# Down products of two expert layers with the weights held and the tokens streamed, token weights applied to the activations, and layer norms in two groups

## Chip, cores and metric

One core of a Trainium2 chip runs the whole program. The metric is the time of one execution on the device in microseconds; lower is better.

## The reference

A small vision tower works on 32 images of 17 tokens (544 tokens, 256 features). Four blocks follow one another, each a layer norm with a mixer and a layer norm with a feed-forward part. The change acts on the feed-forward parts of blocks 1 and 2, two mixtures of experts that compute every expert for every token, and on the layer norms.

```python
def _L1_ffn_ref(x, W1, b1, W2, b2, Wr, br):          # 8 experts, hidden size 1024
    scores = jax.nn.relu(jnp.einsum('bsd,de->bse', x, Wr) + br)
    _, topk_idx = jax.lax.top_k(scores, K)                       # K = 2
    mask = jnp.sum(jax.nn.one_hot(topk_idx, E, dtype=scores.dtype), axis=-2)
    masked = jnp.where(mask > 0, scores, -jnp.inf)
    router_weight = jax.nn.softmax(masked, axis=-1) * mask
    h = jax.nn.relu(jnp.einsum('bsd,edh->ebsh', x, W1) + b1[:, None, None, :])
    y = jnp.einsum('ebsh,ehd->ebsd', h, W2) + b2[:, None, None, :]
    return jnp.einsum('bse,ebsd->bsd', router_weight, y)
def _L2_ffn_ref(x, gate_w, w1, w2, w3):              # 4 live experts, hidden size 1408
    ...
    h = jax.nn.silu(jnp.einsum('td,edh->teh', xf, w1)) * jnp.einsum('td,edh->teh', xf, w3)
    y = jnp.einsum('teh,ehd->ted', h, w2)
    return jnp.einsum('te,ted->td', cw, y)           # cw: two weights per token, else 0
...
h = h + _L1_ffn_ref(_layernorm(h), ...)
h = h + _L2_attn_ref(_layernorm(h), ...)
h = h + _L2_ffn_ref(_layernorm(h), ...)
```

## The kernel before

Tokens lie in 5 tiles of 119 (the last 68) rows for norms and residual, and transposed in two halves of 272 columns for the up products. Each expert stage runs over chunks of 128 hidden units, 64 in the first stage and 44 in the second; every float32 product is made of three fp32r products of a high and a low part. For a chunk, TensorE makes the up products, ScalarE and VectorE turn them into activations and split these in two parts, and a few chunks later (LAG1, LAG2) TensorE makes the down product: activations of a token tile are held, 256 weight columns are streamed, and the sum of one expert grows in PSUM. After the last chunk of an expert VectorE multiplies its sum by the token weights and adds it to the residual. ScalarE makes the high part of each weight chunk, GpSimd the low part, ahead of use. A layer norm takes statistics of each tile on VectorE, one power on GpSimd for all five tiles, then a normalisation per tile on VectorE, and TensorE transposes the result.

Of the kernel before, what the change touches and what calls it, by code (L numbers as in the profile page):

```python
# [17 lines left out]
D = 256  # L18
# [4 lines left out]
TILES = -(-BATCH // GROUP)  # L23
ROWS = GROUP * SEQ
# [21 lines left out]
LAG1, LAG2 = 3, 2  # L46
# [68 lines left out]
def build(nc, dram, out, stop=99):  # L115
    CONST, const_np = constants()
    ctx = ExitStack()
    with ctx:
# [110 lines left out]
        (act_f2, sil), end = carve(flat_in, 0, [(3, HALF), (3, HALF)])  # L229
        assert end <= KD * 8 * 128  # L230
        (hi1, h1), end = carve(BCR, 0, [(RING1, W1C), (SLOTS1 * 2, TOK)])
        assert end <= HEAD
# [7 lines left out]
        rwT = w_out[:, :, :].rearrange("p a b -> p (a b)")[:, 0:TOK]  # L240

# [67 lines left out]
        SUMS = ["f0", "m", "a3"]  # L309
# [5 lines left out]
        def down1_over(engine, q):  # L315

            if q % F1C == F1C - 1:
                engine.wait_ge(sem("f1_y"), TILES * (q // F1C + 1))
            else:
                engine.wait_ge(sem("f1_dn"), q + 1 - (q + 1) // F1C)  # L320

        def down2_over(engine, q):

            if q % F2C == F2C - 1:
                engine.wait_ge(sem("f2_y"), TILES * (q // F2C + 1))
            else:
                engine.wait_ge(sem("f2_dn"), q + 1 - (q + 1) // F2C)
# [5 lines left out]
        def _(sp):  # L333
            loads = {}

            def load(dst, name, s, src=None):
                loads[s] = loads.get(s, 0) + 16
                sp.dma_start(dst, dram[name] if src is None else src).then_inc(sem(s), 16)

# [29 lines left out]
            if stop >= 4:  # L369
# [3 lines left out]
                for g in range(C1 // LOADED):  # L373
                    q = LOADED * g
                    if q >= RING1:

                        down1_over(sp, q - RING1 + LOADED - 1)
                    load(raw1[:, q % RING1:q % RING1 + LOADED, :].rearrange("p a b -> p (a b)"), None,
                         f"ld_g{g % 4}", dram["ws_1"][g])
                    if g == 7 and stop >= 5:  # L380

                        for name, dst in (("w_dq", w_dq), ("w_dkv", w_dkv), ("w_uq", w_uq), ("w_uk", w_uk),
                                          ("w_uv", w_uv), ("w_o2", w_o2)):
                            load(dst, name, "ld_a2")
            if stop >= 6:
                for g in range(C2 // LOADED):
                    q = LOADED * g
                    if g == 0:
                        sp.wait_ge(sem("f1_y"), TILES * E1)
# [6 lines left out]
                    if q >= RING2:  # L396
# [3 lines left out]
                         f"ld_g{g % 3}", dram["ws_2"][g])  # L400
            if stop < 8:
# [13 lines left out]
        def _(pe):  # L415
# [213 lines left out]
            def acc(i):  # L629

                return PS[:N[i], ACC + i // 2, D * (i % 2):D * (i % 2) + D]

            if stop >= 4:
# [21 lines left out]
                def down1(C):  # L655

                    e, c = C // F1C, C % F1C
                    pe.wait_ge(sem("f1_h"), C + 1)
                    w = [v[:, C % RING1, KD * 128:W1C] for v in (hi1, lo1)]
                    for i in range(TILES):  # L660
                        if c == 0 and e >= 1 and i % 2 == 0:
                            pe.wait_ge(sem("f1_acc"), TILES * (e - 1) + min(i + 2, TILES))
                        for a, b in PARTS:
                            last = nc.tensor.matmul(acc(i), h1[:, 2 * (C % SLOTS1) + a, T0[i]:T0[i] + N[i]], w[b],  # L664
                                                    start=c == 0 and i % 2 == 0 and a == b == HI,
                                                    stop=c == F1C - 1 and a == LO, skip_group_check=True)
                        if c == F1C - 1:
                            last.then_inc(sem("f1_y"), 1)
                        elif i == TILES - 1:
                            last.then_inc(sem("f1_dn"), 1)  # L670

                def bias1(n):

                    if n < 2:
                        pe.wait_ge(sem("f1_rw"), 1)
                        if n == 1:
                            pe.wait_ge(sem("f1_rwT_sb"), 1)
                        for i in range(4) if n == 0 else range(4, TILES):
                            last = nc.tensor.transpose(PS[0:E1, 7, 128 * (i % 4):128 * (i % 4) + N[i]],
                                                       rw[:N[i], i, :], ident[:N[i], :N[i]])  # L680
                        last.then_inc(sem("f1_rwT"), 1)
                        return
                    pe.wait_ge(sem("f1_rwT_sb"), 2)
                    if n >= 3:
                        pe.wait_ge(sem("f1_bh"), 2 * (n - 2))
                    for i in range(2 * (n - 2), min(2 * (n - 1), TILES)):
                        last = mm(PS[:N[i], 7, D * (i % 2):D * (i % 2) + D], rwT[0:E1, T0[i]:T0[i] + N[i]], w_b2[0:E1, :])
                    last.then_inc(sem("f1_bias"), 1)
# [102 lines left out]
            if stop >= 6:  # L791
# [24 lines left out]
                def down2(C):  # L816

                    e, c = C // F2C, C % F2C
                    pe.wait_ge(sem("f2_h"), 2 * (C + 1))
                    w = [v[:, C % RING2, 2 * KD * 128:W2C] for v in (hi2, lo2)]  # L820
                    for i in range(TILES):
                        if c == 0 and e >= 1 and i % 2 == 0:
                            pe.wait_ge(sem("f2_acc"), TILES * (e - 1) + min(i + 2, TILES))
                        for a, b in PARTS:
                            last = nc.tensor.matmul(acc(i), h2[:, 2 * (C % SLOTS2) + a, T0[i]:T0[i] + N[i]], w[b],  # L825
                                                    start=c == 0 and i % 2 == 0 and a == b == HI,
                                                    stop=c == F2C - 1 and a == LO, skip_group_check=True)
                        if c == F2C - 1:
                            last.then_inc(sem("f2_y"), 1)
                        elif i == TILES - 1:  # L830
                            last.then_inc(sem("f2_dn"), 1)
# [3 lines left out]
                for C in range(C2 + LAG2):  # L835
                    if C < C2:
                        up2(C, 0)
                        up2(C, 1)
                    if C >= LAG2:
                        down2(C - LAG2)  # L840

# [101 lines left out]
        def _(pool):  # L943
# [95 lines left out]
            if stop >= 6:  # L1039

                for q in range(C2):
                    if q == 2:
                        rstd_of("n2f")
# [30 lines left out]
        def _(act):  # L1074
# [144 lines left out]
            if stop >= 4:  # L1219
# [12 lines left out]
                for C in range(C1):  # L1232
                    e, c = C // F1C, C % F1C
                    act.wait_ge(sem("f1_z"), C + 1)
                    if C >= 3:
                        act.wait_ge(sem("f1_h"), C - 2)
                    if C >= SLOTS1:
                        down1_over(act, C - SLOTS1)
                    b = 2 * (C % 2)
                    A(halves(act_f1[:, C % 3, :]), both(b), ACT.Relu, bias=w_b1[:, e, c:c + 1])  # L1240
                    A(halves(h1[:, 2 * (C % SLOTS1) + HI, :]), both(b), ACT.Relu, bias=w_b1[:, e, c:c + 1])\  # L1241
                        .then_inc(sem("f1_f"), 1)
                    if C + PREP1 < C1:
                        high1(C + PREP1)
                    if C == 1:
                        act.wait_ge(sem("moe_d"), 1)
                        A(rt5[:ROWS, :, 2], rt5[:ROWS, :, 2], ACT.Exp).then_inc(sem("moe_e"), 1)
# [60 lines left out]
            if stop >= 6:  # L1308
# [7 lines left out]
                def high_g(u):  # L1316

                    C, s = u // 2, u % 2
                    act.wait_ge(sem("f2_g"), u + 1)
                    if C >= SLOTS2 and s == 0:  # L1320
                        down2_over(act, C - SLOTS2)
                    A(half(h2[:, 2 * (C % SLOTS2) + HI, :], s), act_f2[:, u % 3, :], ACT.Copy).then_inc(sem("f2_hi"), 1)
# [7 lines left out]
                for u in range(2 * C2):  # L1330
# [4 lines left out]
                    if u >= 1:  # L1335
                        high_g(u - 1)
                    if u % 2 == 0 and u // 2 + PREP2 < C2:
                        high2(u // 2 + PREP2)
                high_g(2 * C2 - 1)
# [31 lines left out]
        def _(dve):  # L1371
# [9 lines left out]
            def norm_stats(L, i, src, ready=None):  # L1381
# [6 lines left out]
                if i >= 2:  # L1388
                    dve.wait_ge(sem("norm_bn"), nth(L, i - 2))
                    ins = V.bn_aggr(mv[:N[i - 2], i - 2, :], st[:N[i - 2], i - 2, :])  # L1390
                    if i == TILES + 1:
                        link(ins)

            def norm(L, src, dst, ready=None):
# [3 lines left out]
                V.tensor_scalar(var[:ROWS, :], mv[:ROWS, :, 1], 1e-5, None, ALU.add).then_inc(sem("norm_var"), 1)  # L1398
                dve.wait_ge(sem("norm_rstd"), NORMS.index(L) + 1)
                for i in range(TILES):  # L1400
                    V.tensor_scalar(dst[:N[i], i, :], src[:N[i], i, :], mv[:N[i], i, 0:1], rstd[:N[i], i:i + 1],  # L1401
                                    ALU.subtract, ALU.mult).then_inc(sem("norm_xn"), 1)

            def top2(vals, rank, m, r, tmp, v2, sels, picks=range(2)):

                P, g, n = vals.shape
                for k in picks:
# [6 lines left out]
                    if k == 0:  # L1414
                        link(V.tensor_scalar(tmp, sels[0], -1.0, 1.0, ALU.mult, ALU.add))
                        link(V.tensor_tensor(v2, vals, tmp, ALU.mult))
                        link(V.tensor_tensor(v2, v2, sels[0], ALU.subtract))

# [207 lines left out]
            if stop >= 4:  # L1626
# [10 lines left out]
                def weights1():  # L1637
# [8 lines left out]
                    V.tensor_tensor(rw[R], rtmp[R], rv2[R], ALU.add).then_inc(sem("f1_rw"), 1)  # L1646

                def split1(C):

                    dve.wait_ge(sem("f1_f"), C + 1)  # L1650
# [392 lines left out]
```

## Time and profile before

| | |
|---|---|
| median of 3 runs | 960.75 us (958.24 to 961.14) |
| profiled execution | 960.45 us, its span 958.6 us |
| TensorE busy, of the span | 792.6 us (83%), 6276 matmuls |
| VectorE / ScalarE / GpSimd busy | 480.1 / 370.2 / 333.3 us |
| mean granted TensorE clock | 0.899 of full speed |
| chain that ended last | TensorE 68%, VectorE 14%, GpSimd 9% |
| first expert stage's down products (L664) | 279.8 to 487.4 us of the span |
| second expert stage's down products (L825) | 655.3 to 863.9 us |

The chain that ended last is followed back from the last instruction, at each step to what released it; its rows give a start, a length and the number of instructions. An engine that is busy for much of the span sets the time only where the chain runs through it. L417 is the line of a helper that issues most matmuls, so one line stands for many products there.

### The profile page before, as it was taken

The page shows a single profiled execution, that of the slowest core. Times are in us where ns is not written, and L with a number is a line of the kernel's source. Part 1 is how long each engine was busy: PE and PEld are TensorE (multiplying, and loading weights), DVE is VectorE, ACT ScalarE, POOL GpSimd, SP SyncE. Part 2 cuts the span into 40 slices and gives each one's busy share as a digit, 9 for nine tenths or more (in the row PEclk, how much of TensorE's full clock was granted, in tenths as well). Part 3 has the DMA queues.
Part 4 walks back from the last instruction along what each step waited for, and adds up shares of the span by engine and source line. Part 5 has one row for each costly group of instructions (what it writes and reads, how often), then busy time and mean ns, then how long its engine had stood idle before and what let it go on. Part 6 is the DMA issues. An engine that isn't in the chain of part 4 may idle for free.

```text
span 958.6 us, 15487 instructions
## 1 busy us (share of the span) xinstructions
PE 792.6 (83%) x6276; PEld 694.5 (72%) x6276; DVE 480.1 (50%) x954; ACT 370.2 (39%) x718; POOL 333.3 (35%) x290
## 2 busy tenths in 40 slices
PE   5775577987699999999947788857999999997646
PEld 3543255655499999999945477647999999996434
DVE  0254459976453222322356455437565555634774
ACT  0121229732144555555420465423444444431220
POOL 0510010994323443343105454335333333301440
PEclk9775788998879999999979999968999999997757
DMA  9400040000002152221040000010123112100000
GB/s 374 145 0 1 1 175 1 1 0 1 0 1 69 64 210 88 89 89 44 2 197 1 1 1 1 2 49 1 67 75 124 67 67 76 58 1 1 3 3 24
DMA packets 9950, 52.10 MB, mean 54 GB/s; under 512 B 2246, under 2 KB 3224, under 8 KB 5784
## 3 DMA queue, kind: packets, MB, share of 16 engines
q1 hardware_dynamic: 9880, 51.12, 14.5%
q8 instruction: 50, 0.82, 0.3%
q14 instruction: 20, 0.16, 0.1%
HBM read 50.56 MB, written 0.56 MB: 53 GB/s over the span
## 4 chain that ended last, share of the span: by engine, by line
PE 68%; DVE 14%; POOL 9%; issue 4%; ACT 4%; DMA 1%; POOLq 0%; SPq 0%; ACTq 0%; DVEq 0%
PE PS L417 45%; PE PS L664 12%; PE PS L825 8%; POOL bc L1000 3%; POOL bc L999 2%; DVE bc L1719 2%; DVE xn L1401 1%; PE PS L427 1%; DMA bc<-w_tok_dram 1%; POOL rstd L955 1%; POOL bc L1030 1%; PE PS L602 1%; DVE st L1387 1%; DVE bc L1735 1%; DVE misc L1738 1%
## 5 line engine op out<-in xcount | busy, mean ns | idle before, releaser
L417 PE MATMUL PS<-bc 32*32 32x68 f32 (+11 forms) x1686 | 138.4, 322 | 49.6 <-DVE bc L1909 14.6
L417 PEld LDWEIGHTS PS<-bc 17*32 17x32 f32 (+8 forms) x1686 | 95.6, 148 | 83.9 <-DVE bc L1909 16.3
L417 PE MATMUL PS<-bc_r 128*128 128x272 f32 x704 | 138.1, 294 | 5.9 <-DVE w_in L1804 5.4
L1010 POOL TENSOR_TENSOR ring_r<-ring,bc_r 128x512 fp32r<-128x512 f32 x64 | 84.0, 1315 | 150.5 <-ACT bc_r L1225 150.5
L1047 POOL TENSOR_TENSOR ring_r<-ring,bc_r 128x768 fp32r<-128x768 f32 x44 | 81.1, 1845 | 137.3 <-ACT bc_r L1314 137.3
L664 PE MATMUL PS<-bc_r 128*119 128x256 f32 (+1 forms) x640 | 123.3, 281 | 0.0
L417 PEld LDWEIGHTS PS<-bc_r 128*128 128x128 f32 x704 | 113.3, 193 | 6.2 <-POOL ring_r L1047 5.6
L1651 DVE TENSOR_TENSOR bc_r<-w_in,bc_r 128x544 fp32r<-128x544 f32 x64 | 46.5, 726 | 139.9 <-ACT bc_r L1241 139.9
L417 PE MATMUL PS<-bc_r,ring_r 128*128 128x272 f32 x352 | 103.5, 294 | 0.0
L417 PE MATMUL PS<-ring_r,bc_r 128*128 128x272 f32 x512 | 101.7, 294 | 0.6 <-issue 0.6
L664 PEld LDWEIGHTS PS<-bc_r 128*119 128x119 f32 (+1 forms) x640 | 94.4, 173 | 0.0
L664 PE MATMUL PS<-ring_r,bc_r 128*119 128x256 f32 (+1 forms) x320 | 89.8, 280 | 0.0
L1804 DVE TENSOR_TENSOR w_in<-w_in,PS 128x272 f32<-128x272 f32 x88 | 38.5, 437 | 95.2 <-ACT w_in L1334 95.2
L1240 ACT ACTIVATE w_in<-PS,w_b 128x544 f32<-128x544 f32 x64 | 45.7, 715 | 103.6 <-PE PS L417 103.6
L825 PE MATMUL PS<-bc_r 128*119 128x256 f32 (+1 forms) x440 | 84.4, 280 | 0.0
L417 PEld LDWEIGHTS PS<-ring_r,bc_r 128*128 128x128 f32 x512 | 82.1, 194 | 1.8 <-issue 1.7
L1334 ACT ACTIVATE w_in<-PS 128x272 f32<-128x272 f32 x88 | 35.0, 398 | 114.9 <-PE PS L417 112.7
L417 PE MATMUL PS<-bc,misc 128*128 128x272 f32 x256 | 69.0, 419 | 11.7 <-POOL bc L1000 9.6
L417 PE MATMUL PS<-ring_r 128*128 128x272 f32 x256 | 74.8, 292 | 0.0
L955 POOL TENSOR_TENSOR rstd<-var,cst 119x5 f32<-119x5 f32 x9 | 10.5, 1172 | 182.8 <-DVE var L1398 182.8
L1811 DVE TENSOR_TENSOR bc_r<-w_in,bc_r 128x272 fp32r<-128x272 f32 x88 | 74.0, 841 | 0.1
L417 PEld LDWEIGHTS PS<-bc,misc 128*128 128x128 f32 x256 | 49.1, 200 | 31.4 <-DVE bc L1611 11.2
(260 smaller groups left out, 1456.5 us busy)
## 6 DMA issues: line engine op xcount, KB each, us to landing
ring<-ws_dram SPq DMA_DIRECT2D x11, 1536.0 KB, 6.7
ring<-ws_dram SPq DMA_DIRECT2D x16, 1024.0 KB, 4.9
bc<-w_cat_dram SPq DMA_DIRECT2D x1, 3080.0 KB, 16.7
bc<-w_o_dram SPq DMA_DIRECT2D x2, 1024.0 KB, 14.5
ring<-w_all_dram SPq DMA_DIRECT2D x8, 256.0 KB, 5.3
bc<-patches_dram SPq DMA_DIRECT2D x1, 1632.0 KB
w_in<-w_in_dram SPq DMA_DIRECT2D x1, 1024.0 KB, 5.0
cst<-consts_dram SPq DMA_DIRECT2D x1, 843.5 KB, 4.3
```

What stands on the lines that cost most here:

```text
L417: return nc.tensor.matmul(dst, lhsT, rhs, start=start, stop=stop)
L664: last = nc.tensor.matmul(acc(i), h1[:, 2 * (C % SLOTS1) + a, T0[i]:T0[i] + N[i]], w[b], start=c == 0 and i % 2 == 0 and a == b == HI, sto ...
L825: last = nc.tensor.matmul(acc(i), h2[:, 2 * (C % SLOTS2) + a, T0[i]:T0[i] + N[i]], w[b], start=c == 0 and i % 2 == 0 and a == b == HI, sto ...
L955: nc.gpsimd.tensor_tensor(rstd[:ROWS, :], var[:ROWS, :], bc(const("mhalf")[:ROWS, :], [ROWS, TILES]), ALU.pow).then_inc(sem("norm_rstd"), 1)
L1000: ins = nc.gpsimd.tensor_tensor(now(t), now(t), b_t(t), ALU.add)
L1010: nc.gpsimd.tensor_tensor(lo1[:, q % RING1, :], raw1[:, q % RING1, :], as_f32(hi1[:, q % RING1, :]), ALU.subtract).then_inc(sem("w_lo"), 1)
L1047: nc.gpsimd.tensor_tensor(lo2[:, q % RING2, :], raw2[:, q % RING2, :], as_f32(hi2[:, q % RING2, :]), ALU.subtract).then_inc(sem("w_lo"), 1)
L1240: A(halves(act_f1[:, C % 3, :]), both(b), ACT.Relu, bias=w_b1[:, e, c:c + 1])
L1334: A(sil[:, u % 3, :], PS[:, 2 * (u % 2), 0:HALF], ACT.Silu).then_inc(sem("f2_s"), 1)
L1651: V.tensor_tensor(h1[:, 2 * (C % SLOTS1) + LO, :], act_f1[:, C % 3, :], as_f32(h1[:, 2 * (C % SLOTS1) + HI, :]), ALU.subtract).then_inc(se ...
L1804: V.tensor_tensor(act_f2[:, u % 3, :], sil[:, u % 3, :], PS[:, 2 * (u % 2) + 1, 0:HALF], ALU.mult).then_inc(sem("f2_g"), 1)
L1811: V.tensor_tensor(half(h2[:, 2 * (C % SLOTS2) + LO, :], s), act_f2[:, u % 3, :], as_f32(half(h2[:, 2 * (C % SLOTS2) + HI, :], s)), ALU.sub ...
```

## The change

The down product of a chunk now holds blocks of the down weights (128 by 128) and streams the activations in halves of 272 tokens: 2 halves, 2 blocks, 3 part products are 12 matmuls, where it was 5 tiles by 3 parts. Its result is transposed (features by tokens), so the token weight has to be applied ahead: the router's weights are transposed, written to DRAM, and read back spread over 128 partitions, one row of 544 per expert, and VectorE multiplies each chunk's activations by its expert's row before the split. One PSUM sum then runs over all chunks of all experts; in the first stage it starts with the bias product. At the end ScalarE takes the sum to SBUF, TensorE transposes it back tile by tile, and VectorE adds it to the residual. ScalarE makes the high part of the first stage's activations by a copy behind the multiplication, where a second Relu from PSUM did. LAG1 grows from 3 to 4. VectorE works out the whole router before it begins on activations. The power of every layer norm is made in two groups, tiles 0 to 2 and tiles 3 to 4, and GpSimd makes the powers ahead of its weight splits, which wait for the end of the norm.

```diff
+EARLY = 3
-LAG1, LAG2 = 3, 2
+LAG1, LAG2 = 4, 2
...
+            def spread_weights(E, stage, rows):
+                row = nc.dram_tensor(f"weight_row_{stage}", (E, TOK), F32).ap()
+                sp.dma_start(row, rwT[0:E, :]).then_inc(sem("st_row"), 16)
+                sp.wait_ge(sem("st_row"), 16 * stage)
+                for e in range(E):
+                    load(rows[e], None, "ld_rw" if e else "ld_rw0", bc(row[e:e + 1, :], [128, TOK]))
...
+            def weights_T(E, stage):
+                pe.wait_ge(sem("moe_rw"), stage)
+                for i in range(TILES):
+                    last = nc.tensor.transpose(PS[0:E, 7 - i // 4, 128 * (i % 4):128 * (i % 4) + N[i]], rw[:N[i], i, 0:E],
+                                               ident[:N[i], :N[i]])
+                last.then_inc(sem("moe_rwT"), 1)
+                pe.wait_ge(sem("moe_rwT_sb"), stage)
+            def back_T(stage):
+                for i in range(TILES):
+                    pe.wait_ge(sem("moe_ev"), 2 * stage - (1 if T0[i] + N[i] <= HALF else 0))
+                    for dd in range(KD):
+                        last = nc.tensor.transpose(PS[:N[i], i, 128 * dd:128 * dd + 128], xT[:, dd, T0[i]:T0[i] + N[i]], ident)
+                    last.then_inc(sem("sum_ps"), 1)
...
                 def down1(C):
-                    for i in range(TILES):
-                        if c == 0 and e >= 1 and i % 2 == 0:
-                            pe.wait_ge(sem("f1_acc"), TILES * (e - 1) + min(i + 2, TILES))
-                        for a, b in PARTS:
-                            last = nc.tensor.matmul(acc(i), h1[:, 2 * (C % SLOTS1) + a, T0[i]:T0[i] + N[i]], w[b],
-                                                    start=c == 0 and i % 2 == 0 and a == b == HI,
-                                                    stop=c == F1C - 1 and a == LO, skip_group_check=True)
+                    for s in range(2):
+                        for dd in range(KD):
+                            for a, b in PARTS:
+                                last = mm(sums(dd, s), w[b][:, 128 * dd:128 * dd + 128],
+                                          half(h1[:, 2 * (C % SLOTS1) + a, :], s), False, C == C1 - 1 and a == LO)
...
                     if C < C1:
                         up1(C)
+                    if C == LAG1:
+                        weights_T(E1, 1)
+                        for dd in range(KD):
+                            for s in range(2):
+                                mm(sums(dd, s), w_b2[0:E1, 128 * dd:128 * dd + 128], half(rwT[0:E1, :], s), True, False)
                     if C >= LAG1:
                         down1(C - LAG1)
-                    if 4 <= C <= 8:
-                        bias1(C - 4)
+                back_T(1)
...
             def rstd_of(L):
-                pool.wait_ge(sem("norm_var"), NORMS.index(L) + 1)
-                nc.gpsimd.tensor_tensor(rstd[:ROWS, :], var[:ROWS, :], bc(const("mhalf")[:ROWS, :], [ROWS, TILES]),
-                                        ALU.pow).then_inc(sem("norm_rstd"), 1)
+                for z, (a, b) in enumerate(((0, EARLY), (EARLY, TILES))):
+                    pool.wait_ge(sem("norm_var"), 2 * NORMS.index(L) + z + 1)
+                    nc.gpsimd.tensor_tensor(rstd[:ROWS, a:b], var[:ROWS, a:b], bc(const("mhalf")[:ROWS, :], [ROWS, b - a]),
+                                            ALU.pow).then_inc(sem("norm_rstd"), 1)
...
+                rstd_of("n1f")
+                pool.wait_ge(sem("norm_xn"), nth("n1f", TILES - 1))
                 for q in range(C1):
-                    if q == 3:
-                        rstd_of("n1f")
                     pool.wait_ge(sem("w_hi"), q + 1)
...
+                for C in range(C1 + 2):
+                    if C < C1:
+                        act.wait_ge(sem("f1_z"), C + 1)
+                        if C >= 3:
+                            act.wait_ge(sem("moe_h"), C - 2)
+                        A(halves(act_f1[:, C % 3, :]), both(2 * (C % 2)), ACT.Relu,
+                          bias=w_b1[:, C // F1C, C % F1C:C % F1C + 1]).then_inc(sem("f1_f"), 1)
...
+                    if C >= 2:
+                        q = C - 2
+                        act.wait_ge(sem("moe_v"), q + 1)
...
+                        A(h1[:, 2 * (q % SLOTS1) + HI, :], act_f1[:, q % 3, :], ACT.Copy).then_inc(sem("moe_hi"), 1)
...
+                def scale2(u):
...
+                    V.tensor_tensor(act_f2[:, u % 4, :], act_f2[:, u % 4, :], half(rwb2[C // F2C], s), ALU.mult)\
+                        .then_inc(sem("moe_v"), 1)
...
+                soft_gate()
+                for k in range(2):
+                    top2(lg, const("rank8")[R, 0:E2], m, rt5[R, :, 3], rtmp[R, :, 0:E2], rv2[R, :, 0:E2], sels, [k])
+                    prod2(k)
+                weights2()
+                prod2(2)
+                prod2(3)
+                weights_row(E2, 2)
+                for u in range(1, 2 * C2 + 2):
+                    if 4 <= u < 2 * C2:
+                        prod2(u)
+                    if u <= 2 * C2:
+                        scale2(u - 1)
+                    if u >= 2:
+                        split2(u - 2)
+                add_out("f2", list(range(TILES)), "n3")
```

The first stage has a like scale1, one multiplication of 544 columns a chunk, and the second stage's down2 is changed as down1 is. In the second stage ScalarE makes the high part of a half chunk three half chunks behind its Silu (it was one), and the ring of activations has four places where it had three.

## Rows read from the trace of the kernel before

**Rows 1.** Chain that ended last: start us, length us, engine, buffer, line, instructions.

```profile
339.70 1.76 PE PS L664 x15
...
724.87 1.76 PE PS L825 x15
726.63 3.02 PE PS L417 x24
```

**Rows 2.** Busy time by engine in the second expert stage; durations of its split (L1811).

```profile
672.00:860.00 188.00, 188.00 (x1534) 188.00 (x1533) 101.94 (x174) 82.71 (x195) 66.62 (x36) 1.00 0.19 68
...
L1811 DVE TENSOR_TENSOR bc_r<-w_in,bc_r x88: 427/436/1387, 650.3 to 860.3; 128x272 fp32r<-128x272 f32 x88
```

**Rows 3.** Chain that ended last, at the norm ahead of the first expert stage.

```profile
253.07 3.71 POOL ring_r L1010 x3
256.79 1.15 POOL rstd L955
257.94 0.03 issue
257.96 3.91 DVE xn L1401 x3
```

More of the change, by code:

```diff
@@ L228, in build @@
         assert end <= KD * 8 * 128
-        (act_f2, sil), end = carve(flat_in, 0, [(3, HALF), (3, HALF)])
+        (act_f2, sil), end = carve(flat_in, 0, [(4, HALF), (3, HALF)])
         assert end <= KD * 8 * 128
         (hi1, h1), end = carve(BCR, 0, [(RING1, W1C), (SLOTS1 * 2, TOK)])
+        assert end <= HEAD
+        (rwb1,), end = carve(BC, end, [(E1, TOK)])
         assert end <= HEAD
@@ L240, in build @@
         rwT = w_out[:, :, :].rearrange("p a b -> p (a b)")[:, 0:TOK]
+        xn_flat = xn[:, :, :].rearrange("p a b -> p (a b)")
+        rwb2 = [xn_flat[:, 0:TOK], xn_flat[:, TOK:2 * TOK], xT[:, 0, :], xT[:, 1, :]]
         (w_dq, w_dkv, w_uq, w_uk, w_uv, w_o2), end = carve(
@@ L307, in nth_T @@
             return TILES * FED.index(L) + i + 1
-        SUMS = ["f0", "m", "a3"]
+        SUMS = ["f0", "m", "f1", "f2", "a3"]
         def nth_sum(L, i=0):
@@ L315, in down1_over, with sums @@
         def down1_over(engine, q):
[L317 to L320, printed above, removed]
+            engine.wait_ge(sem("moe_dn"), q + 1)
         def down2_over(engine, q):
[L324 to L327, printed above, removed]
+            engine.wait_ge(sem("moe_dn"), C1 - 1 + q + 1)
+        def sums(dd, s):
+            return PS[:, ACC + 2 * s + dd, 0:HALF]
         block = ctx.enter_context(nc.Block())
@@ L379, in _ @@
                          f"ld_g{g % 4}", dram["ws_1"][g])
+                    if g == RING1 // LOADED - 1:
+                        sp.wait_ge(sem("moe_rwT_sb"), 1)
+                        spread_weights(E1, 1, [rwb1[:, e, :] for e in range(E1)])
                     if g == 7 and stop >= 5:
@@ L388, in _ @@
                     if g == 0:
-                        sp.wait_ge(sem("f1_y"), TILES * E1)
+                        sp.wait_ge(sem("moe_y"), 2)
                     if g == RING2 // LOADED and stop >= 7:
@@ L400, in _ @@
                          f"ld_g{g % 3}", dram["ws_2"][g])
+                    if g == RING2 // LOADED - 1:
+                        sp.wait_ge(sem("moe_rwT_sb"), 2)
+                        spread_weights(E2, 2, rwb2)
             if stop < 8:
@@ L672, in bias1 @@
[L672 to L688, printed above, removed]
+                    for s in range(2):
[3 more added lines that the diff above has]
+                                          half(h1[:, 2 * (C % SLOTS1) + a, :], s), False, C == C1 - 1 and a == LO)
+                        if C == C1 - 1:
+                            last.then_inc(sem("moe_y"), 1)
@@ L690, in _ @@
+                    if C < C1 - 1:
+                        last.then_inc(sem("moe_dn"), 1)
                 pe.wait_ge(sem("moe_x"), 1)
@@ L816, in down2 @@
                 def down2(C):
-                    e, c = C // F2C, C % F2C
-                    pe.wait_ge(sem("f2_h"), 2 * (C + 1))
+                    pe.wait_ge(sem("moe_h"), C1 + 2 * (C + 1))
                     w = [v[:, C % RING2, 2 * KD * 128:W2C] for v in (hi2, lo2)]
[L821 to L831, printed above, removed]
+                    for s in range(2):
+                        for dd in range(KD):
+                            for a, b in PARTS:
+                                last = mm(sums(dd, s), w[b][:, 128 * dd:128 * dd + 128],
+                                          half(h2[:, 2 * (C % SLOTS2) + a, :], s), C == 0 and a == b, C == C2 - 1 and a == LO)
+                        if C == C2 - 1:
+                            last.then_inc(sem("moe_y"), 1)
+                    if C < C2 - 1:
+                        last.then_inc(sem("moe_dn"), 1)
                 pe.wait_ge(sem("moe_x"), 2)
@@ L838, in _ @@
                         up2(C, 1)
+                    if C == LAG2:
+                        weights_T(E2, 2)
                     if C >= LAG2:
                         down2(C - LAG2)
+                back_T(2)
             if stop >= 7:
@@ L1039, in _ @@
             if stop >= 6:
+                rstd_of("n2f")
+                pool.wait_ge(sem("norm_xn"), nth("n2f", TILES - 1))
                 for q in range(C2):
-                    if q == 2:
-                        rstd_of("n2f")
                     if q == 6 and stop >= 7:
@@ L1231, in _ @@
                 act.wait_ge(sem("ld_f1"), 96)
[L1232 to L1242, printed above, removed]
+                for C in range(C1 + 2):
[5 more added lines that the diff above has]
+                          bias=w_b1[:, C // F1C, C % F1C:C % F1C + 1]).then_inc(sem("f1_f"), 1)
+                    if C == 0:
+                        act.wait_ge(sem("moe_d"), 1)
+                        A(rt5[:ROWS, :, 2], rt5[:ROWS, :, 2], ACT.Exp).then_inc(sem("moe_e"), 1)
+                    if C >= 2:
+                        q = C - 2
+                        act.wait_ge(sem("moe_v"), q + 1)
+                        if q >= SLOTS1:
+                            down1_over(act, q - SLOTS1)
+                        A(h1[:, 2 * (q % SLOTS1) + HI, :], act_f1[:, q % 3, :], ACT.Copy).then_inc(sem("moe_hi"), 1)
                     if C + PREP1 < C1:
                         high1(C + PREP1)
-                    if C == 1:
-                        act.wait_ge(sem("moe_d"), 1)
-                        A(rt5[:ROWS, :, 2], rt5[:ROWS, :, 2], ACT.Exp).then_inc(sem("moe_e"), 1)
+                for s in range(2):
+                    act.wait_ge(sem("moe_y"), s + 1)
+                    A(xT[:, :, HALF * s:HALF * (s + 1)], both(ACC + 2 * s), ACT.Copy).then_inc(sem("moe_ev"), 1)
             if stop >= 5:
@@ L1334, in _ @@
                     A(sil[:, u % 3, :], PS[:, 2 * (u % 2), 0:HALF], ACT.Silu).then_inc(sem("f2_s"), 1)
-                    if u >= 1:
-                        high_g(u - 1)
+                    if u >= 3:
+                        high_g(u - 3)
                     if u % 2 == 0 and u // 2 + PREP2 < C2:
                         high2(u // 2 + PREP2)
-                high_g(2 * C2 - 1)
+                for u in range(2 * C2 - 3, 2 * C2):
+                    high_g(u)
+                for s in range(2):
+                    act.wait_ge(sem("moe_y"), 2 + s + 1)
+                    A(xT[:, :, HALF * s:HALF * (s + 1)], both(ACC + 2 * s), ACT.Copy).then_inc(sem("moe_ev"), 1)
             if stop >= 7:
@@ L1390, in norm_stats @@
                     ins = V.bn_aggr(mv[:N[i - 2], i - 2, :], st[:N[i - 2], i - 2, :])
-                    if i == TILES + 1:
+                    if i - 1 in (EARLY, TILES):
                         link(ins)
+                        a, b = (0, EARLY) if i - 1 == EARLY else (EARLY, TILES)
+                        V.tensor_scalar(var[:ROWS, a:b], mv[:ROWS, a:b, 1], 1e-5, None, ALU.add).then_inc(sem("norm_var"), 1)
             def norm(L, src, dst, ready=None):
@@ L1417, in top2, with weights_row @@
                         link(V.tensor_tensor(v2, v2, sels[0], ALU.subtract))
+            def weights_row(E, stage):
+                dve.wait_ge(sem("moe_rwT"), stage)
+                V.tensor_copy(rwT[0:E, 0:4 * ROWS].rearrange("p (a b) -> p a b", a=4), four(PS[0:E, 7, :], ROWS))
+                V.tensor_copy(rwT[0:E, T0[4]:T0[4] + N[4]], PS[0:E, 6, 0:N[4]]).then_inc(sem("moe_rwT_sb"), 1)
             def split_x(L, parts, ready):
@@ L1645, in weights1, with scale1 @@
                     link(V.tensor_tensor(rv2[R], sels[1], w3d(rt5[R, :, 5]), ALU.mult))
-                    V.tensor_tensor(rw[R], rtmp[R], rv2[R], ALU.add).then_inc(sem("f1_rw"), 1)
+                    V.tensor_tensor(rw[R], rtmp[R], rv2[R], ALU.add).then_inc(sem("moe_rw"), 1)
+                def scale1(C):
+                    dve.wait_ge(sem("f1_f"), C + 1)
+                    if C == 0:
+                        dve.wait_ge(sem("ld_rw0"), 16)
+                    if C == F1C:
+                        dve.wait_ge(sem("ld_rw"), 16 * (E1 - 1))
+                    V.tensor_tensor(act_f1[:, C % 3, :], act_f1[:, C % 3, :], rwb1[:, C // F1C, :], ALU.mult)\
+                        .then_inc(sem("moe_v"), 1)
@@ L1648, in split1 @@
                 def split1(C):
-                    dve.wait_ge(sem("f1_f"), C + 1)
+                    dve.wait_ge(sem("moe_hi"), C + 1)
                     V.tensor_tensor(h1[:, 2 * (C % SLOTS1) + LO, :], act_f1[:, C % 3, :],
-                                    as_f32(h1[:, 2 * (C % SLOTS1) + HI, :]), ALU.subtract).then_inc(sem("f1_h"), 1)
-                def acc1(e):
-                    for i in range(TILES):
-                        n = e * TILES + i
-                        dve.wait_ge(sem("f1_y"), e * TILES + min(2 * (i // 2) + 2, TILES))
-                        if e >= 1 and i == 0:
-                            dve.wait_ge(sem("f1_acc"), n)
-                        V.scalar_tensor_tensor(h[:N[i], i, :], PS[:N[i], ACC + i // 2, D * (i % 2):D * (i % 2) + D],
-                                               rw[:N[i], i, e:e + 1], h[:N[i], i, :], ALU.mult, ALU.add)\
-                            .then_inc(sem("f1_acc"), 1)
-                        if e == E1 - 1:
-                            norm_stats("n2", i, h, ("f1_acc", n))
@@ L1666, in bias1 @@
-                def bias1(n):
-                    if n < 2:
-                        dve.wait_ge(sem("f1_rwT"), n + 1)
-                        if n == 0:
-                            V.tensor_copy(rwT[0:E1, 0:4 * ROWS].rearrange("p (a b) -> p a b", a=4),
-                                          four(PS[0:E1, 7, :], ROWS)).then_inc(sem("f1_rwT_sb"), 1)
-                        else:
-                            V.tensor_copy(rwT[0:E1, T0[4]:T0[4] + N[4]], PS[0:E1, 7, 0:N[4]]).then_inc(sem("f1_rwT_sb"), 1)
-                        return
-                    dve.wait_ge(sem("f1_bias"), n - 1)
-                    for i in range(2 * (n - 2), min(2 * (n - 1), TILES)):
-                        V.tensor_tensor(h[:N[i], i, :], PS[:N[i], 7, D * (i % 2):D * (i % 2) + D], h[:N[i], i, :], ALU.add)\
-                            .then_inc(sem("f1_bh"), 1)
@@ L1681, in _ @@
-                top2(rsc[R], const("rank8")[R, :], m, rt5[R, :, 3], rtmp[R], rv2[R], sels, [0])
-                for C in range(C1 + LAG1):
-                    if C < C1:
-                        split1(C)
-                    if C == 0:
-                        top2(rsc[R], const("rank8")[R, :], m, rt5[R, :, 3], rtmp[R], rv2[R], sels, [1])
-                        V.tensor_tensor(rt5[R, :, 2], m[1], m[0], ALU.subtract).then_inc(sem("moe_d"), 1)
-                    if C == 2:
-                        weights1()
-                    if 4 <= C <= 8:
-                        bias1(C - 4)
-                    if C == 9:
-                        dve.wait_ge(sem("f1_bh"), TILES)
-                    if C >= LAG1 and (C - LAG1) % F1C == F1C - 1:
-                        acc1((C - LAG1) // F1C)
@@ L1696, in _ @@
-                norm("n2", h, xn, ("f1_acc", E1 * TILES))
+                                    as_f32(h1[:, 2 * (C % SLOTS1) + HI, :]), ALU.subtract).then_inc(sem("moe_h"), 1)
+                top2(rsc[R], const("rank8")[R, :], m, rt5[R, :, 3], rtmp[R], rv2[R], sels)
+                V.tensor_tensor(rt5[R, :, 2], m[1], m[0], ALU.subtract).then_inc(sem("moe_d"), 1)
+                weights1()
+                weights_row(E1, 1)
+                for C in range(C1 + 1):
+                    if C < C1:
+                        scale1(C)
+                    if C >= 1:
+                        split1(C - 1)
@@ L1699, in _ @@
+                add_out("f1", list(range(TILES)), "n2")
             if stop >= 5:
@@ L1805, in prod2 @@
+                    V.tensor_tensor(act_f2[:, u % 4, :], sil[:, u % 3, :], PS[:, 2 * (u % 2) + 1, 0:HALF],
                                     ALU.mult).then_inc(sem("f2_g"), 1)
+                def scale2(u):
+                    C, s = u // 2, u % 2
+                    dve.wait_ge(sem("f2_g"), u + 1)
+                    if u == 0:
+                        dve.wait_ge(sem("ld_rw0"), 32)
+                    if u == 2 * F2C:
+                        dve.wait_ge(sem("ld_rw"), 16 * (E1 + E2 - 2))
+                    V.tensor_tensor(act_f2[:, u % 4, :], act_f2[:, u % 4, :], half(rwb2[C // F2C], s), ALU.mult)\
+                        .then_inc(sem("moe_v"), 1)
@@ L1815, in acc2 @@
-                def acc2(e):
-                    for i in range(TILES):
-                        n = e * TILES + i
-                        dve.wait_ge(sem("f2_y"), e * TILES + min(2 * (i // 2) + 2, TILES))
-                        if e >= 1 and i == 0:
-                            dve.wait_ge(sem("f2_acc"), n)
-                        V.scalar_tensor_tensor(h[:N[i], i, :], PS[:N[i], ACC + i // 2, D * (i % 2):D * (i % 2) + D],
-                                               rw[:N[i], i, e:e + 1], h[:N[i], i, :], ALU.mult, ALU.add)\
-                            .then_inc(sem("f2_acc"), 1)
-                        if e == E2 - 1:
-                            norm_stats("n3", i, h, ("f2_acc", n))
@@ L1827, in _ @@
-                for C in range(C2 + LAG2):
-                    if C < C2:
-                        for s in range(2):
-                            prod2(2 * C + s)
-                            if 2 * C + s >= 1:
-                                split2(2 * C + s - 1)
-                    if C == C2:
-                        split2(2 * C2 - 1)
-                    if C == 0:
-                        soft_gate()
-                    if C in (1, 2):
-                        top2(lg, const("rank8")[R, 0:E2], m, rt5[R, :, 3], rtmp[R, :, 0:E2], rv2[R, :, 0:E2], sels, [C - 1])
-                    if C == 3:
-                        weights2()
-                    if C >= LAG2 and (C - LAG2) % F2C == F2C - 1:
-                        acc2((C - LAG2) // F2C)
@@ L1843, in _ @@
-                dve.wait_ge(sem("f2_acc"), TILES * E2)
-                norm("n3", h, xn)
+                        .then_inc(sem("moe_h"), 1)
+                soft_gate()
[13 more added lines that the diff above has]
+                        split2(u - 2)
```

29 lines of the change are left out of this document (10 added, 19 removed).

## Prediction

> In both expert stages TensorE sets the pace. For each chunk of hidden units the old down product is 15 matmuls in 1.76 us, in the first stage and in the second; 24 matmuls of the second stage's up products, 272 columns each, take 3.02 us [rows 1]. The new down product is 12 matmuls of that same form, so about 1.51 us: 0.25 us less a chunk. With 64 and 44 chunks that is 16 + 11 = 27 us, all on the path.
>
> What moves to other engines has to fit under the new periods of about 3.0 and 4.5 us. In the second stage VectorE is busy 101.94 of 188 us, 2.6 us a chunk; it gains two multiplications, 0.44 us each when undisturbed but up to 1.39 us [rows 2], so 3.5 to 5.4 us a chunk against 4.5. I allow 4 us for waits there.
>
> The norm ahead of the first expert stage waited 3.71 us for GpSimd's weight splits, then 1.15 us for the power, and three normalisations took 3.91 us beside those splits [rows 3]. Ordering the norm first saves some 6 us, and as much in the second stage. The two groups hide most of one power, about 0.8 us in each of seven other norms: 6 us. Against this, each stage now needs its token weights, sent out to memory and spread back, before the first down product: I estimate 8 us more waiting at the first and 3 at the second, less 2 for the bias products that go.
>
> Sum: 27 - 4 + 12 + 6 - 11 + 2 = 32 us less.
>
> It would end slower if VectorE's multiplications all met GpSimd: 5.4 us for each of 44 chunks against 4.78 before costs 27 us, which with 20 us of waiting at the starts outweighs the first stage's 16 and the norms' 18, at about 974 us.
>
> I predict 929 us, range 914 to 945; faster 0.91, unchanged 0.03, slower 0.06.

## The result and the profile after

| | before | after |
|---|---|---|
| median | 960.1 us (958.24 to 961.14, 4 runs) | 932.39 us (932.28 to 935.72, 4 runs) |
| profiled execution, its span | 960.45 us, 958.6 us | 935.72 us, 933.8 us |

The ratio is 0.9722, with a 95% interval of 0.9695 to 0.9749: 27 us less (24 to 29). The traced execution of the changed kernel is the slowest of its four, so the stage times read from it hold some 3 us that the median does not.

The chain that ended last, after the change; the columns are start us, length us, what. All matmuls now stand under the helper's line, L436, so a whole stage is one row.

```profile
255.17 6.51 PE PS L436 x30
...
271.53 0.48 PE PS L652 x5
...
272.84 1.50 DMA weight_row<-w_out
274.35 3.44 DMA bc<-weight_row
...
277.88 0.74 DVE w_in L1688
278.64 0.67 ACT bc_r L1263
279.33 0.74 DVE bc_r L1694
280.11 188.53 PE PS L436 x1476
...
636.46 0.48 PE PS L652 x5
...
637.77 1.41 DMA weight_row<-w_out
639.19 3.52 DMA xn<-weight_row
...
645.04 189.95 PE PS L436 x1476
```

From its first down product on, each expert stage is one run of TensorE in the chain, as in [rows 1], but ahead of each stands something new: the row of token weights goes out to memory and comes back, 4.9 us both times, and after it a multiplication, a copy and a split follow one another before the first down product. L652 is the transposition of the weights.

The period in the steady part is read from the spacing of one instruction that comes once a chunk. VectorE's multiplications in the first stage (start us, us, engine, line, operation):

```profile
399.71 1.81 DVE L1688 TENSOR_TENSOR w_in<-w_in,bc 128x544 f32<-128x544 f32 x1
...
402.73 1.81 DVE L1688 TENSOR_TENSOR w_in<-w_in,bc 128x544 f32<-128x544 f32 x1
```

GpSimd's weight splits, in the same stage and in the second:

```profile
399.63 1.31 POOL L1026 TENSOR_TENSOR ring_r<-ring,bc_r 128x512 fp32r<-128x512 f32 x1 [1.71 <-ACT bc_r L1241]
...
698.15 2.07 POOL L1063 TENSOR_TENSOR ring_r<-ring,bc_r 128x768 fp32r<-128x768 f32 x1 [2.50 <-ACT bc_r L1335]
702.70 2.07 POOL L1063 TENSOR_TENSOR ring_r<-ring,bc_r 128x768 fp32r<-128x768 f32 x1 [2.48 <-ACT bc_r L1335]
```

A chunk takes 402.73 - 399.71 = 3.02 us in the first stage, where [rows 1] gave 1.76 + 1.51 = 3.27, and 4.55 us in the second, where they gave 4.78. Busy time by engine in the two steady stretches (length; then busy us and instructions of PE, which is TensorE, PEld, its weight loads, DVE, which is VectorE, ACT, which is ScalarE, and POOL, which is GpSimd; then granted clock, DMA share, GB/s):

```profile
306.00:465.00 159.00, 159.00 (x1267) 159.00 (x1266) 123.94 (x108) 90.68 (x152) 61.48 (x47) 1.00 0.26 92
...
657.00:835.00 178.00, 178.00 (x1407) 177.84 (x1407) 131.42 (x236) 81.64 (x192) 74.12 (x36) 1.00 0.20 72
```

TensorE is never idle in either. VectorE in the second stage goes from 101.94 of 188 us [rows 2] to 131.42 of 178, 3.4 us a chunk, and is idle for the rest.

At the norm ahead of the first expert stage, where [rows 3] had a wait for three weight splits and normalisations of 3.91 us, and at the norm ahead of the second, the chain now reads:

```profile
250.57 0.88 POOL rstd L971
...
251.47 0.42 DVE xn L1428
...
612.33 3.04 ACT bc_r L1335 x4
```

GpSimd's weight splits are off it. At the first norm its power of 0.88 us is left; at the second, ScalarE's four high parts of weights have become the next thing to wait for.

The second stage as a whole hardly became shorter. From its first router product to the first add of its result (rows of the chain, and one of TensorE's rows in order of time), before:

```profile
639.67 3.81 PE PS L417 x20
...
863.17 0.88 DVE h L1821 x2
```

and after:

```profile
617.79 3.81 PE L436 MATMUL PS<-w_gate,xT 128*119 128x4 f32 x20 [0.37 <-ACT xT L1116]
...
841.07 0.76 DVE h L1464 x2
```

That is 223.5 us before and 223.3 after; in three runs told below that keep this stage and undo the norms' half of the change, or a part of that half, it is 220.7 to 220.9. The same stretch of the first stage went from 222.7 us (263.96 to 486.61) to 214.0 (255.17 to 469.13).

### The profile page after: what moved, and what is told of

Its sections match the earlier page's. It is cut to its first block, busy times and chain, and to the rows that moved or that the text cites. A ratio compares the mean times of both kernels' runs of the same rounds, so it can differ in the third digit from the quotient of the medians.

```text
span 933.8 us, 15060 instructions
## 1 busy us (share of the span) xinstructions
PE 773.7 (83%) x5975; PEld 676.8 (72%) x5975; DVE 597.0 (64%) x1062; ACT 369.0 (40%) x722; POOL 348.1 (37%) x299
## 4 chain that ended last, share of the span: by engine, by line
PE 66%; DVE 16%; POOL 8%; ACT 5%; issue 3%; DMA 2%; SPq 0%; DVEq 0%; ACTq 0%; POOLq 0%
PE PS L436 63%; POOL bc L1016 4%; POOL bc L1015 2%; DVE bc L1729 2%; PE PS L446 1%; DMA bc<-w_tok_dram 1%; POOL bc L1046 1%; DVE st L1412 1%; PE PS L621 1%; DVE bc L1586 1%; POOL rstd L971 1%; DVE bc L1745 1%; DVE misc L1748 1%; DVE xn L1428 1%; DVE bc L1644 1%
## 5 line engine op out<-in xcount | busy, mean ns | idle before, releaser
L436 PE MATMUL PS<-bc_r 128*128 128x272 f32 x1568 | 314.1, 293 | 16.9 <-DVE bc_r L1832 8.9
L436 PEld LDWEIGHTS PS<-bc_r 128*128 128x128 f32 x1568 | 255.1, 192 | 18.4 <-issue 8.3
L436 PE MATMUL PS<-bc_r,ring_r 128*128 128x272 f32 x784 | 228.0, 292 | 0.0
L436 PE MATMUL PS<-bc 32*32 32x68 f32 (+11 forms) x1686 | 140.2, 327 | 49.2 <-DVE bc L1916 14.6
L436 PEld LDWEIGHTS PS<-bc 17*32 17x32 f32 (+8 forms) x1686 | 96.1, 149 | 85.2 <-DVE bc L1916 16.3
L436 PEld LDWEIGHTS PS<-bc_r,ring_r 128*128 128x128 f32 x784 | 150.8, 192 | 0.0
L1063 POOL TENSOR_TENSOR ring_r<-ring,bc_r 128x768 fp32r<-128x768 f32 x44 | 90.6, 2062 | 108.6 <-ACT bc_r L1335 107.6
L1688 DVE TENSOR_TENSOR w_in<-w_in,bc 128x544 f32<-128x544 f32 x64 | 107.0, 1673 | 5.1 <-DMA bc<-weight_row 5.1
L436 PE MATMUL PS<-ring_r,bc_r 128*128 128x272 f32 x512 | 101.1, 293 | 0.6 <-issue 0.6
L971 POOL TENSOR_TENSOR rstd<-var,cst 119x3 f32<-119x3 f32 (+1 forms) x18 | 15.0, 848 | 217.5 <-DVE var L1419 217.5
L436 PEld LDWEIGHTS PS<-ring_r,bc_r 128*128 128x128 f32 x512 | 82.9, 193 | 0.7 <-issue 0.7
L436 PE MATMUL PS<-bc,misc 128*128 128x272 f32 x256 | 67.6, 420 | 11.6 <-POOL bc L1016 9.5
L436 PE MATMUL PS<-ring_r 128*128 128x272 f32 x256 | 75.3, 294 | 0.0
L436 PEld LDWEIGHTS PS<-bc,misc 128*128 128x128 f32 x256 | 50.5, 203 | 28.3 <-POOL bc L1016 10.4
L1644 DVE TENSOR_TENSOR_SCAN bc<-PS,bc 128x544 f32<-128x544 f32 x50 | 59.9, 1265 | 0.5 <-ACT PS L1208 0.5
L436 PEld LDWEIGHTS PS<-ring_r 128*128 128x128 f32 x256 | 49.4, 193 | 0.0
L1241 ACT ACTIVATE bc_r<-ring 128x512 fp32r<-128x512 f32 x64 | 39.2, 620 | 24.6 <-PE PS L621 24.6
```

Of the source, the lines that this page charges most:

```text
L436: return nc.tensor.matmul(dst, lhsT, rhs, start=start, stop=stop)
L971: nc.gpsimd.tensor_tensor(rstd[:ROWS, a:b], var[:ROWS, a:b], bc(const("mhalf")[:ROWS, :], [ROWS, b - a]), ALU.pow).then_inc(sem("norm_rstd ...
L1063: nc.gpsimd.tensor_tensor(lo2[:, q % RING2, :], raw2[:, q % RING2, :], as_f32(hi2[:, q % RING2, :]), ALU.subtract).then_inc(sem("w_lo"), 1)
L1241: A(hi1[:, q % RING1, :], raw1[:, q % RING1, :], ACT.Copy).then_inc(sem("w_hi"), 1)
L1644: V.tensor_tensor_scan(hs_ring[:, k % RINGS, :], across(2 * (k % 2)), bx[:, c, :], 0.0, ALU.mult, ALU.add).then_inc(sem("m_hs"), 1)
L1688: V.tensor_tensor(act_f1[:, C % 3, :], act_f1[:, C % 3, :], rwb1[:, C // F1C, :], ALU.mult)\
```

## The experiments

**Norms put back.** The changed kernel without its second half:

```diff
-                rstd_of("n1f")
-                pool.wait_ge(sem("norm_xn"), nth("n1f", TILES - 1))
                 for q in range(C1):
+                    if q == 3:
+                        rstd_of("n1f")
...
-                for z, (a, b) in enumerate(((0, EARLY), (EARLY, TILES))):
-                    pool.wait_ge(sem("norm_var"), 2 * NORMS.index(L) + z + 1)
+                pool.wait_ge(sem("norm_var"), NORMS.index(L) + 1)
...
```

> The changed kernel with the norms put back: one power for five tiles, and GpSimd's power behind its first weight splits again; the down products as changed. My theory: the shorter down products give 27 us, and the wait for the token weights with the low clock behind it takes about 14 us of that back, so the down products alone leave some 13 us and the norms the other 15: about 946 us here. Rival A: the down products' gain was wholly eaten by the token weights and the norms made the whole difference: 957 us or more. Rival B: the norms hid under other work and gave next to nothing: below 937 us.

Measured: 951.22 us (949.11 to 953.66), 0.9923 of before (0.9905 to 0.9941). The down products alone give 8.5 us; the norms, on top of them, 18.8 us. Neither rival holds, but the expectation missed too, by 5 us: the down products alone were worth less than the 13 us it gave them.

**Norms alone.** The kernel before with the other half, the reverse of the diff above.

> The kernel before with the norms' part alone: powers in two groups, GpSimd's powers ahead of its weight splits. My theory: about 15 us faster than before, 945 us. Rival A (the norms made the whole difference): about 933 us. Rival B (next to nothing): 957 us or more.

Measured: 946.26 us (945.1 to 946.71), 0.9865 of before (0.9848 to 0.9881): 13.4 us. With the norms in place the down products are thus worth 946.26 - 932.39 = 13.9 us. The halves add up to 22 us alone and to 27 or 28 together. The intervals of the ratios, 2 to 3 us each, do not quite cover that gap, but the traced executions do not show it either: their spans are shorter by 11.3 and 15.6 us for the halves and by 24.8 for both. It stays open.

**Two matmuls more in each chunk.**

```diff
-                            for a, b in PARTS:
+                            for a, b in PARTS[:2] + PARTS[1:] if dd == 0 else PARTS:
                                 last = mm(sums(dd, s), w[b][:, 128 * dd:128 * dd + 128],
```

> The changed kernel with two more matmuls in every chunk's down product (one part product is added twice in half of the blocks, so the sum is another one): 14 of 272 columns, 1.76 us by 0.126 us each, as long as the 15 matmuls of before. My theory: TensorE sets the pace in both stages, so 108 chunks x 0.25 us = 27 us come on top: about 959 us. Rival: with the new multiplications, 1.81 us each beside GpSimd's splits in the first stage, VectorE sets the pace or nearly, and the added matmuls partly hide: below 948 us.

Measured: 961.45 us (960.84 to 963.91), 1.0024 of before (1.0014 to 1.0034). The 216 matmuls cost 29.1 us, 0.135 us each (25.3 us by the spans of the traced executions, 959.1 and 933.8 us; at the spacing of 3.02 us for 24 they come to 27.2), and TensorE stayed busy for all of the steady stretches. This is the price of TensorE's time in the two stages; VectorE's longer multiplications hide nothing of it that these runs could show.

**Rows of token weights fetched ahead.**

```diff
-                row = nc.dram_tensor(f"weight_row_{stage}", (E, TOK), F32).ap()
-                sp.dma_start(row, rwT[0:E, :]).then_inc(sem("st_row"), 16)
-                sp.wait_ge(sem("st_row"), 16 * stage)
+                row = dram["patches"][0:E, 0, :]
...
-                        sp.wait_ge(sem("moe_rwT_sb"), 1)
+                        sp.wait_ge(sem("norm_xn"), nth("n1f", TILES - 1))
...
-                        sp.wait_ge(sem("moe_rwT_sb"), 2)
+                        sp.wait_ge(sem("moe_rs"), 2)
```

> The changed kernel with the spread rows taken from an input that is already in memory, fetched as soon as the norm (first stage) or the router's products (second stage) are done; so the token weights are not applied, other numbers are multiplied in, and the write of the row to memory and its reading back no longer stand between router and first multiplication. The rest is kept. My theory: the write and the reading back, 1.50 + 3.44 us in the first stage and 1.41 + 3.52 us in the second by the chain, are on the path, and with them go some low clock: 920 to 924 us. Rival: behind them the router on VectorE or the splits would end last anyway, and less than 4 us come back: 928 us or more.

Measured: 922.5 us (920.68 to 923.43), 0.9609 of before (0.9592 to 0.9627): 9.9 us come back, so the trip through memory is on the path in both stages. The chain of this run has no DMA at either place; it has the transposition of the weights (L650)

```profile
271.96 0.48 PE PS L650 x5
...
630.60 0.48 PE PS L650 x5
```

and TensorE's own rows behind it (the last field is its idle time and what ended it):

```profile
273.30 2.10 PE L434 MATMUL PS<-w_out,w_b 8*128 8x272 f32 x8 [0.87 <-DVE w_out L1448]
275.38 0.39 PE L434 MATMUL PS<-bc_r 128*128 128x272 f32 x1
...
634.02 0.36 PE L434 MATMUL PS<-bc_r 128*128 128x272 f32 x1 [2.95 <-DVE bc_r L1830]
```

The like rows after the change:

```profile
272.87 2.10 PE L436 MATMUL PS<-w_out,w_b 8*128 8x272 f32 x8 [0.87 <-DVE w_out L1450]
280.11 0.60 PE L436 MATMUL PS<-bc_r 128*128 128x272 f32 x1 [5.15 <-DVE bc_r L1694]
...
645.04 0.56 PE L436 MATMUL PS<-bc_r 128*128 128x272 f32 x1 [8.11 <-DVE bc_r L1832]
```

The rows with w_out and w_b are the bias products of the first stage. The first down product now comes 275.38 - 271.96 = 3.4 us behind the start of the transposition in the first stage, and 634.02 - 630.60 = 3.4 us in the second. The same gaps after the change are 280.11 - 271.53 = 8.6 us and 645.04 - 636.46 = 8.6 us: 5.2 us each, near the 9.9 us that came back.

**One group of powers,** with GpSimd's new order kept (the second part of the first diff above), and **GpSimd's old order,** with two groups kept (its first part).

> The changed kernel with one power for all five tiles in every norm, GpSimd's order (powers first, splits behind the norm) kept. My theory: the two groups are worth 0.7 to 0.9 us at each of nine norms, as the chains show at three of them (from the last add to the first normalisation 2.79 us before, 1.88 us after at one): 7 to 8 us, so about 940 us. Rival: a power of two or three columns is 0.86 us where one of five is 1.17 us, and only this 0.3 us a norm counts: 935 us.

> The changed kernel with GpSimd's order of before: the power of the norms ahead of the two expert stages again behind the first three and two weight splits; two groups kept. My theory: with both parts of the norms undone the loss was 18.8 us, and 7 to 8 of them belong to the groups, so 11 to 12 us here: about 944 us. Rival: the groups lose their use wherever GpSimd splits first, and the order alone costs nearly the whole: 948 us or more.

Measured: with one group 940.8 us (937.74 to 943.04), 0.9826 of before (0.9807 to 0.9845), so the groups are worth 8.4 us; with the old order 941.94 us (940.8 to 942.84), 0.9833 of before (0.9817 to 0.985), so the order is worth 9.5 us. Together 18.0 us, beside 18.8 with both undone. The kernel before took 958.1 us beside these two runs, 2 us less than beside the changed kernel; by the ratios the groups are worth 10.0 us and the order 10.7. Both rivals fall. At the norm behind the first expert stage the one-group run shows the groups' gain (start us, us):

```profile
474.19 0.30 DVE h L1461
...
474.90 0.31 DVE st L1411
475.21 0.22 DVE mv L1414 x2
...
475.46 0.18 DVE var L1422
...
475.71 1.18 POOL rstd L970
...
476.91 1.71 DVE xn L1425 x5
```

and the changed kernel at the same place:

```profile
471.68 0.30 DVE h L1464
...
472.43 0.18 DVE var L1419
...
472.68 0.86 POOL rstd L971
...
473.56 1.71 DVE xn L1428 x5
```

From the last add to the first normalisation it is 2.72 us with one group and 1.88 us with two: the power of three columns is 0.32 us shorter, and the last tile's statistics (0.31 us) and its aggregate come behind the start of the first power instead of ahead of it.

What the order alone is worth at the two norms shows from the last output product to the first router product at the first, and from the last add to the first router product at the second (TensorE's rows in order of time at the first, the chain at the second). With the old order:

```profile
243.69 5.34 PE L621 MATMUL PS<-w_out,bc 128*119 128x256 f32 x24
259.89 0.97 PE L436 MATMUL PS<-w_r,xT 128*119 128x8 f32 x4 [0.37 <-ACT xT L1116]
...
613.35 0.42 DVE h L1762
625.52 3.81 PE PS L436 x20
```

and in the changed kernel, where the router products start at 255.17 and 617.79 us:

```profile
242.87 5.34 PE L621 MATMUL PS<-w_out,bc 128*119 128x256 f32 x24
...
611.24 0.42 DVE h L1762
```

At the first norm that is 10.9 us with the old order and 7.0 with the new, at the second 12.2 and 6.5: 3.9 and 5.6 us, together the 9.5 measured.

## Why the prediction was right

The time fell from 960.1 to 932.4 us, where 929 was forecast. The main cause has two parts. TensorE, which sets the pace of both expert stages, needs 0.25 us less for each of the 64 chunks of the first and 0.23 us less for each of the 44 of the second: adding two matmuls a chunk back cost 29.1 us and took the whole gain away, 961.5 us. The way of the token weights through memory gives 9.9 us of that back, and the down products alone, without the norms, made the kernel only 8.5 us faster. The layer norms ahead of TensorE's work are the other part, 13 us alone and 19 on top of the down products.

- *Shorter down products, 27 us.* Right. The period of a chunk went from 3.27 to 3.02 us and from 4.78 to 4.55 us, with TensorE busy throughout at full clock, and adding the two matmuls of 272 columns back cost 29.1 us.
- *Waits on VectorE, 4 us.* Not seen in the steady part. In the first stage VectorE's multiplication took 1.81 us beside GpSimd's split where it takes 0.72 undisturbed, and the chunk still ran in TensorE's 3.02 us; four chunks lie between an up product and its down product, and no run changed that number. In the second stage VectorE needed 3.4 us of 4.55, just under the 3.5 to 5.4 that had been allowed. The case in which every operation meets GpSimd did not come about: in the steady part GpSimd splits once a chunk, and one VectorE operation in the chunk takes longer for it. Only at the end of the second stage, where no more up products fill the time, does TensorE wait for VectorE, 0.8 us ahead of its last two down products (837.31 us).
- *The token weights, 8 us of waiting at the first stage and 3 at the second.* The sum was right, the spread less so. TensorE waits 0.9 + 5.2 us at the first stage where it had no such wait, and 8.1 + 2.0 us at the second where it waited 5.4 for the router's work on VectorE: 6.0 and 4.7 us more. With the way through memory cut out 9.9 us came back; out and back it is 4.9 us at both stages.
- *Bias products, 2 us.* They did not go; eight matmuls of 2.1 us stand ahead of the first down product. But TensorE waits 5.2 us more behind them, so they cost nothing there, and the ten of before, some 3.3 us between the chunks, are gone.
- *GpSimd's order, 6 us at each of two norms.* Sized 12, measured 9.5, of which 3.9 us at the first norm. There the chain of before had 3.71 us of weight splits ahead of the power, and I took them for saved in full; but VectorE's adds and statistics ran beside them, and with the splits gone they stand on the chain themselves (3.5 us, of which 2.2 behind the last output product). At the second it is 5.6 us, and then four copies on ScalarE, 3.04 us, ended last.
- *Two groups of powers, 6 us.* Measured 8.4 us by going back to one group. Two powers in a row are 0.86 us each where one of five columns was 1.17 us, so it is less a hiding of the power than a shorter first one that starts ahead of the last statistics.

The sum was 32 us and the result 27. The terms as measured (29.1 - 9.9 + 18.0) come to 37 us by the medians, some 10 more than the result. By the traced executions they nearly close: 959.1 us of span with two matmuls more, 921.3 with the way through memory cut out and 947.3 with the norms put back, against 933.8, give 25.3 - 12.5 + 13.5 = 26.3 us, where 958.6 - 933.8 is 24.8. The level of the changed kernel counts twice in this sum, and its trace is 3 us above its median; so what was given back beyond the terms lies between 1.5 and 10 us, and no run isolates it. Parts of it can be pointed at. The attention between the two expert stages, which the change does not touch, took 128.1 us where it took 124.3, at a lower granted clock. TensorE came out of its wait at the second stage's start at a low clock: 95 matmuls there took 14.98 us, 3 us more than at 0.126 us each, where before the 24 behind the wait took 4.76, 1.7 us more. The 0.8 us at the end of the second stage come on top.

The second stage kept almost nothing: from its router products to its end it takes 223.3 us where it took 223.5, and 220.7 to 220.9 in three runs that differ from the changed kernel in the norms alone, although its 44 chunks run 10 us faster. The waits at its start (4.7 us more), the low clock behind them (1.3 more) and the 0.8 us at its end are most of what ate this. The first stage kept 8.7 us. For the second 11 - 4 - 3 = 4 us had been forecast: the 4 us for VectorE were not needed, and costs that the sum did not have came in their place, so here the number is nearer than the reasons.

The rival, 974 us with VectorE as the new limit, is ruled out: TensorE runs without a gap in the steady part of both stages, and two matmuls more a chunk cost their full price.

## What to carry to other kernels

Where one engine runs without a gap, matmuls saved are worth their issue spacing (here 0.126 us for 272 columns), and the work that moved to engines with slack cost TensorE nothing in the steady part, with two to four chunks between producer and consumer. What costs is what the new order puts ahead of the first chunk: a value that must go out to DRAM and come back took 4.9 us twice and ate a third of the matmuls' gain. A stage of fewer chunks has less to pay such a start from: here the second kept at most 3 us. A row of the chain that names one engine hides what ran beside it: before a wait is booked as saved, look for when the next engine would have been ready.

## What the runs showed of the hardware

VectorE's operations with two operands in SBUF took longer beside a GpSimd split, and one with an operand in PSUM did not. The first stage's multiplications, from the trace after the change (min, median, max ns):

```profile
L1688 DVE TENSOR_TENSOR w_in<-w_in,bc x64: 716/1809/1815, 277.9 to 463.1; 128x544 f32<-128x544 f32 x64
```

and from the second stage before the change, where the multiplication with one operand from PSUM (L1804) fell into GpSimd's split:

```profile
700.99 1.85 POOL L1047 TENSOR_TENSOR ring_r<-ring,bc_r 128x768 fp32r<-128x768 f32 x1 [2.94 <-ACT bc_r L1314]
...
701.41 0.44 DVE L1804 TENSOR_TENSOR w_in<-w_in,PS 128x272 f32<-128x272 f32 x1 [0.72 <-ACT w_in L1334]
701.76 1.38 DVE L1811 TENSOR_TENSOR bc_r<-w_in,bc_r 128x272 fp32r<-128x272 f32 x1
```

The multiplication L1688 at 399.71 us started 0.08 us behind GpSimd's split and ended 0.58 us behind the split's end. L1804 started inside a split in 39 of its 88 instructions and took 0.44 us each time; the VectorE split behind it (L1811), with both operands in SBUF, took 1.38 us where it takes 0.43 undisturbed. GpSimd's splits of the second stage became longer too, 2.06 us where they took 1.85. The Trainium skill's page "SBUF — State Buffer", section "Who interferes with whom", says that a VectorE instruction with two SBUF inputs and a GpSimd instruction that reads SBUF exclude each other, the one that starts second waiting for the whole of the first; the 1.81 us and 1.38 us and the unmoved 0.44 us agree.

The granted clock differed in a stage whose work was not touched. Two stretches of the attention before (columns as in the windows above):

```profile
545.00:570.00 25.00, 18.83 (x176) 16.79 (x176) 15.03 (x30) 16.00 (x25) 14.26 (x15) 1.00 0.01 2
...
620.00:627.00 7.00, 5.51 (x48) 3.38 (x42) 0.79 (x4) 1.41 (x5) 0.00 (x0) 1.00 0.00 0
```

and the like stretches after:

```profile
526.00:551.00 25.00, 18.75 (x162) 16.89 (x161) 14.24 (x28) 14.45 (x23) 14.24 (x15) 0.93 0.00 1
...
601.00:611.00 10.00, 8.64 (x55) 5.34 (x53) 0.84 (x3) 1.41 (x5) 0.00 (x0) 0.83 0.01 2
```

At 1.00 the clock is the higher of its two levels, 2.4 GHz, throughout; at 0.93 and 0.83 part of the stretch ran at 1.2 GHz. Sixteen matmuls ahead of the last add took 5.37 us where they took 3.69. From its first product to its last add the stage took 124.3 us before, 126.9 to 127.0 in the four runs that have only part of the change (norms put back, norms alone, one group of powers, GpSimd's old order), and 128.1 in the changed kernel and in the two runs that keep all of it (rows fetched ahead, two matmuls more a chunk). So it is not a chance of one execution. What sets the clock off in this stage was not tried.
